# Two attention layers on 8 cores: second layer's weighted sums taken in unsplit fp32 with four column groups, and small changes around them

**Trace summary.** How to read it: one execution, slowest core, us unless ns; L and a number is a source line. 1 busy time by engine, 2 the same in 40 slices (tenths; PEclk the granted TensorE clock), 3 DMA queues, 4 the chain that set the end, 5 groups by cost and what they waited for, 6 DMA issues and landing times.

```text
span 644.8 us, 7619 instructions; the slowest of 8 cores (638.7 to 644.8 us)
## 1 busy us (share of the span) xinstructions
PE 601.5 (93%) x2447; PEld 424.4 (66%) x2447; DVE 478.5 (74%) x762; ACT 514.5 (80%) x1081; POOL 455.5 (71%) x330
## 2 busy tenths in 40 slices
PE   7999899999989999998999999999988999797996
PEld 4776667677758767775867776777655665464552
DVE  1986887988777788677788786477588887787553
ACT  2988889998889998879989888867698877386561
POOL 2276786873738777776878765866788899699480
PEclk9985999999999999999999999999999999899897
DMA  8900000000000000000000000000000000000001
GB/s 236 321 18 1 0 2 0 1 1 1 0 2 0 2 1 1 1 1 0 2 1 1 1 1 0 2 2 0 1 1 1 1 1 11 23 2 16 17 20 45
DMA packets 4999, 11.82 MB, mean 18 GB/s; under 512 B 800, under 2 KB 1120, under 8 KB 4448
## 3 DMA queue, kind: packets, MB, share of 16 engines
q1 hardware_dynamic: 4960, 11.34, 5.5%
HBM read 9.24 MB, written 2.10 MB: 18 GB/s over the span
## 4 chain that ended last, share of the span: by engine, by line
PE 68%; DVE 15%; ACT 11%; issue 4%; DMA 1%; SPq 0%; ACTq 0%
PE mx L505 11%; PE st L533 8%; PE acc_own L553 8%; PE acc_own L554 7%; PE acc_own L555 7%; DVE negmax L947 7%; ACT mx L781 4%; PE acc L568 4%; PE acc L569 4%; PE acc L645 3%; PE acc L646 2%; DVE p_hi L977 2%; DVE nm_cols L961 2%; ACT e_t L815 2%; PE acc L642 2%
## 5 line engine op out<-in xcount | busy, mean ns | idle before, releaser
L446 POOL TENSOR_TENSOR p_lo<-e_t,p_hi 128x512 fp32r<-128x512 f32 x227 | 290.3, 1295 | 122.5 <-DVE p_hi L977 77.2
L947 DVE TENSOR_REDUCE negmax<-mx 128x1 f32<-128x512 f32 x368 | 249.5, 687 | 104.3 <-PE mx L505 102.9
L781 ACT ACTIVATE mx<-mx,negmax 128x512 f32<-128x512 f32 x240 | 160.4, 668 | 40.1 <-DVE negmax L947 36.7
L815 ACT ACTIVATE e_t<-st 128x512 f32<-128x512 f32 x256 | 154.0, 603 | 19.8 <-PE st L533 18.8
L505 PE MATMUL mx<-k_stack,q_stack 96*128 96x512 f32 x368 | 153.7, 426 | 13.8 <-ACT mx L781 12.1
L452 POOL TENSOR_TENSOR p_lo<-e,p_hi 128x1024 fp32r<-128x1024 f32 x51 | 120.9, 2404 | 23.5 <-ACT p_hi L852 13.7
L977 DVE TENSOR_REDUCE p_hi<-e_t 128x512 fp32r<-128x512 f32 x159 | 107.3, 676 | 2.0 <-ACT e_t L815 2.0
L533 PE MATMUL st<-q_stack,k_stack 98*128 98x512 f32 x256 | 104.7, 411 | 3.5 <-ACT e_t L815 2.9
L505 PEld LDWEIGHTS mx<-k_stack,q_stack 96*128 96x128 f32 x368 | 70.3, 191 | 56.7 <-ACT mx L781 29.6
L553 PE MATMUL acc_own<-p_hi,xt_hi 128*128 128x512 f32 x256 | 106.5, 416 | 1.0 <-DVE y L1000 1.0
L554 PE MATMUL acc_own<-p_hi,xt_lo 128*128 128x512 f32 x256 | 101.8, 398 | 0.0
(11 more groups left out here) (130 smaller groups left out, 721.5 us busy)
## 6 DMA issues: line engine op xcount, KB each, us to landing
xt_raw<-in_xt SPq DMA_DIRECT2D x4, 1024.0 KB, 18.2
x_own<-in_x SPq DMA_DIRECT2D x4, 512.0 KB, 10.2
x_oth<-in_x SPq DMA_DIRECT2D x4, 512.0 KB, 10.5
out<-y SPq DMA_DIRECT2D x8, 256.0 KB, 2.4
w_vn_sb<-in_w_vn SPq DMA_DIRECT2D x1, 256.0 KB, 4.9
w_v_sb<-in_w_v SPq DMA_DIRECT2D x1, 256.0 KB, 17.2
w_all_sb<-in_w_all SPq DMA_DIRECT2D x1, 160.0 KB, 2.8
w_fgh_sb<-in_w_fgh SPq DMA_DIRECT2D x1, 96.0 KB, 6.1
```

Source lines behind the costliest of these rows:

```text
L446: eng.tensor_tensor(p_lo[:, t % RING, :], e_t[:, t % RING, :], p_hi[:, t % RING, :].bitcast(F32), ALU.subtract).then_inc(lo_ok["pool"], 1)
L781: eng.activation(row_bank(k), row_bank(k), ACT.Exp, bias=negmax[:, kind, s, c:c + 1], accum_out=lpart[:, kind, s, c:c + 1]).then_inc(rowsu ...
L815: eng.activation(e_t[:, t % RING, :], st[:, t % 2, :], ACT.Exp).then_inc(exp_ok, 1)
L947: eng.tensor_reduce(negmax[:, maxima_of(unit), s, c:c + 1], row_bank(k), AX.X, ALU.max, negate=True)\
```

**Timings so far.**

- median of 3 runs: 647.7 us (lowest 647.07)
- the profiled execution: 646.63 us, span of its slowest core 644.8 us
- spans of the 8 cores: 638.7 to 644.8 us
- busy: PE, DVE, ACT, POOL: 93%, 74%, 80%, 71% of the span
- layer 1's pairs on TensorE: from about 491 us to 634 us

**Task.**

```python
# layer 0: x is (4, 256, 4096) after the reshape, q and k have 32 rows, v has 256
q = einsum('dc,bcn->bdn', q_weight, xf);  k = einsum('dc,bcn->bdn', k_weight, xf)
v = einsum('oc,bcn->bon', v_weight, xf)
attn = softmax(einsum('bdi,bdj->bij', q, k), axis=-1)
x = gamma[0] * einsum('bcj,bij->bci', v, attn) + x
# layer 1: f, g, h have 32 rows, wv is (256, 32)
f = wf x + bf;  g = wg x + bg;  h = wh x + bh
attn = softmax(einsum('bcq,bck->bqk', f, g), axis=-1)
x0 = einsum('bck,bqk->bcq', h, attn)
x = (wv x0 + bv) * gamma[0] + x
```

**Change tried.**

- Layer 1's exponentials are no longer split. Groups of 1 to 5 pairs are multiplied at once: three key tiles in turn go to PSUM rows 0 to 31, 32 to 63 and 64 to 95, each with 32 columns of an fp32 `h_st`. Rows 96 to 127 take a product of ones with a sum of those exponentials, made by GpSimd (a pair's two tiles, `s2`) and, for two pairs in a row, by VectorE (`s4`). There are 128 tile products and 50 of ones. Row tiles all stand ahead of the group's products.
- `xs` has 128 rows, and w_o is stacked three times, which adds the three groups.
- The low part of a maximum is made by two VectorE reductions (the high part negated, then the sum of the whole and that) instead of a subtraction.
- For the last unit of layer 0 (unit 7), `gh0` is added by a second fp32 product into the same bank, not by VectorE.
- `h_st` needs no low part. Seven fp32r products with zeros at the start are two in fp32. The ring of exponentials has ten places, and a few places of the plan are others.

```diff
-WRING = 6
+WRING = 10
+SRING = 6
+def groups_of(i):
+    cuts = {0: [0, 5, 6, 10, SECOND, NW], NOWN - 1: [0, 4, 8, 12, 14, NW]}.get(i, [0, 4, 8, 11, NW])
+    return [list(range(i * NW + a, i * NW + b)) for a, b in zip(cuts, cuts[1:])]
+WGROUPS = [group for i in range(NOWN) for group in groups_of(i)]
+ENDS = {group[-1]: g for g, group in enumerate(WGROUPS)}
+DOUBLED = [group[2 * d - 2 * (len(group) // 3)] for group in WGROUPS for d in range(len(group) // 3)]
...
-WSPLITS = ("aawaacaaaaabaacaccaaacaaaawaaacccaacaacaaawaaadwdaccwacacwawdcdb")
...
 # GpSimd
-                if WLO[w] == "pool":
-                    eng.wait_ge(hi1_ok[WHI[w]], nth(WHI, WHI[w], w))
-                    eng.tensor_tensor(p1_lo[:, w % WRING, :], e1[:, w % WRING, :],
-                                      p1_hi[:, w % WRING, :].bitcast(F32), ALU.subtract).then_inc(lo1_ok["pool"], 1)
+                eng.wait_ge(exp1_ok, w + 1)
+                if w >= SRING:
+                    eng.wait_ge(pv1_done, GROUP_OF[w - SRING] + 1)
...
+                eng.tensor_tensor(s2[:, w % SRING, :], e1[:, w % WRING, 0:QB], e1[:, w % WRING, QB:2 * QB], ALU.add)\
+                   .then_inc(s2_ok, 1)
...
 # TensorE, fold1
-                eng.wait_ge(gsum_ok, 2 * (unit - NOWN + 1))
-                eng.matmul(aux[0:3 * D, 0, :], fold[:, :], y[:, 0, :], start=True, stop=True).then_inc(fgh_psum, 1)
+                eng.wait_ge(gsum_ok, 2 * (unit - NOWN + 1) - (unit == NBLK - 1))
+                if unit == NBLK - 1:
+                    eng.matmul(aux[0:3 * D, 0, :], fold[0:2 * D, :], gh0[:, at(unit - NOWN)], start=True, stop=False)
+                eng.matmul(aux[0:3 * D, 0, :], fold[:, :], y[:, 0, :], start=(unit < NBLK - 1), stop=True)\
+                   .then_inc(fgh_psum, 1)
...
 # TensorE, sums1
-                        eng.matmul(acc[0:HW, 0, :], h_st[:, j, :], p1_hi[:, w % WRING, cols], start=first, stop=False)
-                        mm = eng.matmul(acc[0:HW, 0, :], h_st[:, j, :], p1_lo[:, w % WRING, cols], start=False,
-                                        stop=last)
...
+                for n in range(0, len(tiles), 3):
+                    for place, (v, half) in enumerate(tiles[n:n + 3]):
+                        mm = eng.matmul(acc[place * D:(place + 1) * D, 0, :], h_st[:, (2 * v + half) % KT, :],
+                                        e1[:, v % WRING, half * QB:(half + 1) * QB], start=(opens and n == 0),
+                                        stop=(closes and n + 3 + place >= len(tiles)))
+                    if n // 3 < len(sums):
+                        signal, value, total = sums[n // 3]
+                        eng.wait_ge(signal, value)
+                        mm = eng.matmul(acc[XROWS:P, 0, :], ones[:, :], total, start=(opens and n == 0),
+                                        stop=(closes and n // 3 == len(sums) - 1))
                 mm.then_inc(pv1_done, 1)
...
 # TensorE, start of the program
-            for _ in range(7):
+            for _ in range(2):
                 eng.matmul(mx[:, 0, :], zeros[:, 0:P], zeros, start=True, stop=True)
...
 # TensorE, the loop over pairs
-                for row in rows[:len(rows) // 2]:
+                for row in rows:
                     row_tile(row)
...
-                sums1(w, rows[len(rows) // 2:])
+                if w in ENDS:
+                    sums1(w)
...
 # ScalarE
-            def hi1(w):
-                if WHI[w] == "act":
-                    eng.wait_ge(exp1_ok, w + 1)
-                    eng.activation(p1_hi[:, w % WRING, :], e1[:, w % WRING, :], ACT.Copy).then_inc(hi1_ok["act"], 1)
...
 # VectorE, maximum
-                eng.tensor_tensor(lo, whole, hi.bitcast(F32), ALU.subtract).then_inc(nm_step[kind], 1)
+                eng.tensor_reduce(minus_hi, hi, AX.X, ALU.max, negate=True).then_inc(nm_step[kind], 1)
+                eng.wait_ge(nm_step[kind], 4 * idx + 3)
+                eng.tensor_reduce(lo, parts, AX.X, ALU.add).then_inc(nm_step[kind], 1)
...
 # VectorE, take_sums of layer 0's other half
+                    if unit < NBLK - 1:
+                        eng.wait_ge(gsum_ok, 2 * idx + 1)
+                        eng.tensor_tensor(y[0:2 * D, 0, :], y[0:2 * D, 0, :], gh0[:, at(unit - NOWN)], ALU.add)\
+                           .then_inc(gsum_ok, 1)
...
+            def double(w):
+                n = DOUBLED.index(w)
+                eng.wait_ge(s2_ok, w + 2)
+                if n >= 2:
+                    eng.wait_ge(pv1_done, GROUP_OF[DOUBLED[n - 2]] + 1)
+                eng.tensor_tensor(s4[:, n % 2, :], s2[:, w % SRING, :], s2[:, (w + 1) % SRING, :], ALU.add)\
+                   .then_inc(s4_ok, 1)
```

More of the change, by code:

```diff
@@ L41 @@
 KROWS = STACK + 2
-HW = 2 * D + 1
+XROWS = 3 * D
 LAYER1 = NBLK
@@ L52 @@
 SKEW = 20
-WRING = 6
+WRING = 10
+SRING = 6
 XT_FIRST = 6
 EARLY = ((8, 0, 5, 3, 15, 29),
-         (8, 5, 6, 7, 7, 16),
+         (8, 5, 6, 7, 6, 15),
          (8, 6, 7, 7, 20, 22),
@@ L73 @@
 SLOT = {tile: t for t, tile in enumerate(TILES)}
+def groups_of(i):
[3 more added lines that the diff above has]
+ENDS = {group[-1]: g for g, group in enumerate(WGROUPS)}
+GROUP_OF = {w: g for g, group in enumerate(WGROUPS) for w in group}
+BLOCK_SUMMED = [ENDS[(i + 1) * NW - 1] + 1 for i in range(NOWN)]
+FIRST_SUMMED = ENDS[SECOND - 1] + 1
+DOUBLED = [group[2 * d - 2 * (len(group) // 3)] for group in WGROUPS for d in range(len(group) // 3)]
 def kind_of(unit):
@@ L147 @@
         if own:
[L148 removed]
+            after, js = (unit + 1, (2, 4, 8, 19)) if p + 1 < NOWN else (NBLK - 1, (12, 13, 13, 21))
             for c in range(CT):
@@ L190 @@
         plan("wact", w, "take_sums1", unit)
-    for stage, after in (("turn_l", 0), ("spread_l", 1), ("widen0", 4), ("widen1", 8)):
+    for stage, after in (("turn_l", 0), ("spread_l", 2), ("widen0", 4), ("widen1", 9)):
         plan("wtensor", w + after, stage, unit)
-    for stage, after in (("invert_l", 0), ("normalise", 3), ("finish0", 7), ("finish1", 9)):
+    for stage, after in (("invert_l", 1), ("normalise", 3), ("finish0", 4), ("finish1", 9)):
         plan("wdve", w + after, stage, unit)
@@ L214 @@
 WAYS = {"a": ("act", "pool"), "b": ("act", "dve"), "c": ("dve", "pool"), "d": ("dve", "dve"), "w": ("whole", "whole")}
[L215 to L218, removed]
-WSPLITS = ("aawaacaaaaabaacaccaaacaaaawaaacccaacaacaaawaaadwdaccwacacwawdcdb")
+SPLITS = ("daacbccccccccccccccccadaccccccccccccccacaccaccabccbdbdccbcacccac"
+          "ccdbacacccccacccacccaccaacbbacccacaccccccccccbaaccacacccacaccccc"
+          "ccccacacacccacccacccccacacccacccacccccccacccacacccacbccdccacccad"
+          "cccaawaaaaaaaadacaadbccaaacdbabbaadacacabacaaaabaacdcaacaaaaaaaa")
 HI, LO = zip(*(WAYS[way] for way in SPLITS))
-WHI, WLO = zip(*(WAYS[way] for way in WSPLITS))
 def nth(kinds, kind, t):
@@ L243, in build @@
         ks = sb("k_stack", [P, N], F32R)
-        h_st = sb("h_st", [P, KT, HW], F32R)
+        h_st = sb("h_st", [P, KT, D])
         u_st = sb("u_st", [P, KT, P], F32R)
@@ L253, in build @@
         wl = sb("wl", [P, 2, SUB, NBLK])
-        nm = sb("nm", [P, 2, SUB])
-        nm_again = sb("nm_again", [P, SUB])[:, :]
+        nm_parts = sb("nm_parts", [P, 2, SUB, 2])
+        again_parts = sb("again_parts", [P, SUB, 2])
         lower = sb("lower", [P, SUB])
         decay = sb("decay", [P, SUB])
-        nm_cols = sb("nm_cols", [P, 2, SUB, KROWS], F32R)
+        nm_cols = sb("nm_cols", [P, 2, SUB, KROWS])
         lsum = sb("lsum", [P, 2, SUB])
@@ L266, in build @@
         w_u = sb("w_u", [P, CT, 2 * D])
-        w_o_sb = sb("w_o_sb", [2 * D, C])
+        w_o_sb = sb("w_o_sb", [XROWS, C])
+        ones = sb("ones", [P, D])
         gam = sb("gam", [P, 2])
@@ L288, in build @@
             xt_hi = sb("xt_hi", [P, KT, C], F32R, layer0)
[L289 to L294, removed]
+        e1 = sb("e1", [P, WRING, 2 * QB])
+        s2 = sb("s2", [P, SRING, QB])
+        s4 = sb("s4", [P, 2, QB])
+        xs = sb("xs", [P, QB])
+        first_sums = y[:, 1, :]
         l_inv = sb("l_inv", [P, SUB])
-        x0n = sb("x0n", [2 * D, QB])
+        x0n = sb("x0n", [XROWS, QB])
         st, acc_own = psum("st", 2), psum("acc_own", 2)
@@ L338, in build @@
         fgh_psum, h_rows_ok, fg_hi, fg_ok = sem("fgh_psum"), sem("h_rows_ok"), sem("fg_hi"), sem("fg_ok")
-        h_turned, h_hi_ok, h_ok = sem("h_turned"), sem("h_hi_ok"), sem("h_ok")
+        h_turned, h_ok = sem("h_turned"), sem("h_ok")
         st1_psum, exp1_ok, pv1_done = sem("st1_psum"), sem("exp1_ok"), sem("pv1_done")
-        hi1_ok = {e: sem(f"hi1_{e}") for e in ("act", "dve")}
-        lo1_ok = {e: sem(f"lo1_{e}") for e in ("dve", "pool")}
+        s2_ok, s4_ok = sem("s2_ok"), sem("s4_ok")
         xs_ok, l_turned, l_inv_ok, x0_ok = sem("xs_ok"), sem("l_turned"), sem("l_inv_ok"), sem("x0_ok")
@@ L449, in _ @@
             for w in range(NOWN * NW):
-                if WLO[w] == "pool":
-                    eng.wait_ge(hi1_ok[WHI[w]], nth(WHI, WHI[w], w))
```

(91 more changed lines are left out.)

52 lines of the change are left out of this document (19 added, 33 removed).

**Outcome.** The edit saved 1.8% of the run time.

The kernel after takes 635.1 us (median; 634.3 to 636.4) for 647.4 before: 0.9815 of it, 95% interval 0.9802 to 0.9827. The forecast was 623 us.

The account below looks back on a forecast made before the run. TensorE was taken to set the pace in layer 1's pairs, with GpSimd close behind. 647.7 - 20 (products) - 7 (maxima) + 2.5 (batching) gave about 623 us, 8 times in 10 between 610 and 663.

Parts of the forecast that it names:

- Step one, the products: Layer 1's products on TensorE: 65 us before, 45 after if four column groups run side by side, 20 us less.
- The strongest way to the other side: In layer 1's products only neighbouring column groups overlap: 89 us instead of 65, time about 665; slower by over 2% 0.22.
- Step two, the maxima: VectorE's two subtractions of 4.4 us, ahead of transposes TensorE idles 7.7 us for, become short reductions: 7 us less.
- Step three, what batching costs: Batching layer 1's products makes ScalarE's exponentials come in bursts: 2 to 3 us more.

**Why the forecast gave twice the gain that came.**

**The main cause.** The kernel went from 647.4 to 635.1 us, and 9 to 10 of those 12 us are had without the column groups: the kernel before with nothing but the new low part of the maxima took 637.2 us, 0.9851 of before. The new products do save 16 to 17 of the 20 us forecast, but 13 us are given back in the row tiles and scores around them. They now go at the pace of VectorE's maxima: with those taken over half their columns the kernel after took 626.0 us, 9 less, the largest single effect measured in it. Some of this was there with the old products too: where neither kernel is at half clock, the halving saved 6.2 of 74.2 us with the new products and 2.9 of 78.2 with the old.

**Step one, the products: right, and 3 us short.** The forecast put them at 65 us before and 45 after if four column groups run side by side. TensorE's starts give 65.4 and 48.4 us. The four fp32 products of a pack (three key tiles and one product of ones, in the four column groups) start within 0.02 us and the pack takes 0.87 us, one product's 0.89. The Trainium skill, "TensorE: Matmul & The Clock Gate", section "Part 3: Packing small matmuls", says that matmuls in different column groups run at the same time and reports 2.38 times the speed for three; this trace agrees and shows four, in fp32. The strongest way to the other side, that the two records of each fp32 product would let only neighbours overlap, is refuted: the trace shows the first records of all four together, then the second ones.

**Step two, the maxima: right in kind, too small.** The forecast took off 7 us for two subtractions of 4.4 us that held up the transposes. The measured price was 9 to 10 us. The 7.7 us of waiting went, and with them two dips to half clock of 3.4 us each (a mean of 0.83 over 10 us), just behind the two waits. They stood in the trace of the kernel before and were left out of the sum. The subtraction of four elements a partition was slow because it ended only when GpSimd's two subtractions did, at 596.1 us both, while a reduction beside them took 0.16 us. On one core a second such subtraction came through after the first of GpSimd's two, in 1.99 us, and that core's span was 638.7 us for 643 to 645 on the others. The Trainium skill, "SBUF — State Buffer", section "SBUF: two separate sides", states that VectorE and GpSimd share a pair of ports as an exclusive lock, and that an operation of VectorE with two inputs in SBUF needs it against a GpSimd operation that reads SBUF. This trace agrees: the subtractions were blocked, over two GpSimd operations in a row in 15 of 16 cases, and the reductions weren't.

**Step three, what batching costs: the step that failed.** The products now come in batches of several packs, and the row tiles and scores stand together between them. The forecast gave that 2 to 3 us, for exponentials in bursts. Between the kernel with the old products and new maxima and the kernel after, products fell by 16 us (64.3 to 48.4), row tiles rose by 6.6 (27.0 to 33.6) and scores by 6.7 (32.5 to 39.2): 13 us back. A row tile costs TensorE 0.23 us and VectorE 0.64 (ten maxima in 6.44 us), and there are two banks for them. Before, two products of 0.23 us stood behind each row tile, so TensorE needed about as long as VectorE. Now two scores and two row tiles need 0.92 us of TensorE and 1.29 of VectorE, and TensorE's timeline has them 1.29 and 1.30 us apart. While the products run VectorE idles 2 to 3 us. TensorE's weight loads waited 16.1 us for the maxima, 4.3 before. Of VectorE the forecast looked only at the subtractions; that its total had room (105 us busy of 144) hid that it had none between the batches.

**How much of that pace is new.** The halving of the maxima with the old products left the time as it was (637.0 for 637.2 us), but by chance. In that run a leftover subtraction of 128x4 elements fell beside GpSimd's work and took 4.6 us for 1.0, TensorE stood 3.4 us behind it, and it had 6.8 us at half clock in that part for none. In the middle of the pairs, with 62 of the 84 row tiles and without half clock in any of the four kernels, the halving brought 78.2 us to 75.3 with the old products and 74.2 to 68.0 with the new. So what the maxima cost about doubled with the batches, from 2.9 to 6.2 us there.

**What the 13 us are made of.** By part of the stretch, row tiles and scores rose by 2.5 us in the first 20 key tiles (14.9 to 17.4), by 8.8 in the middle (36.3 to 45.1) and by 1.9 in the last 28 (8.4 to 10.3). The first is the clock: there are no products for the first five pairs, and some 10 us at half clock around 500 us; with the first group cut in two the rise is gone and the kernel took 632.6 us, 2.5 less. Of the middle 8.8, the two halvings give 3.3 to the maxima. A change between packs and whole-array matmuls costs about 0.3 us there and back, of which 0.19 falls on the row tiles and scores; with nine batches there that is some 2 us, an estimate. The rest of the middle, nearly 4 us, is not explained. The last part has no row tiles, and there ScalarE sets a pace: with exponentials of half width as well that part took 25.8 us for 28.2, but only 0.8 us less in the middle. (That whole run took 618.4 us, 7.6 less than with half maxima, and some of this is the clock, as the 10.2 us at half clock of the run with half maxima were gone.)

**What did not hold, and what is open.** I took the batches for the root and expected another order to bring 6 to 10 us. With half of the row tiles between the packs the kernel took 633.7 us, no difference from 635.1 that shows; that order has 36 batches for 16, which pays back by estimate what it could bring. In groups of three pairs, with the first group cut, it took 635.5, 3 more than with the cut alone, and VectorE has nine more sums there. So neither settles what order, length of batch or number of banks would take the pace away. GpSimd's additions took 1.31 us each, 80 us in all, and waited for TensorE 38 us of the 117 from 515 us on, so it wasn't what held the pairs up.

**What to carry to other kernels.**

When a stage's main engine gets faster work, cost the stage anew for every engine between the places where the work now stands, not over the whole: the slack that a second engine has in the mean may lie where it can't be used. A busy share that stays at 94% can hide waits; the distance from one matmul's start to the next shows them. In a change of several parts run the small one alone first: here a reduction for a subtraction of four elements a partition was worth more than what the new products left. And where a change seems to do nothing, compare the two runs part by part: an equal total can be a gain and an unrelated loss.

**What the hardware showed that I had not expected.**

- Four fp32 products in four column groups cost 0.87 us, one 0.89 us, though each goes in two records.
- A subtraction of 128x4 elements took 4.37 us beside GpSimd and a reduction of the same size 0.16 us. In 15 of 16 cases it waited for two GpSimd subtractions in a row, in one for one (1.99 us).
- A wait of 4 us on TensorE cost more than itself: 3.4 us at half clock followed each of the two, and without them the stretch was 5.3 us shorter at the first and 5.2 at the second.
- A pack followed by a whole-array matmul took 1.00 us, and the two row tiles behind it 0.65 for 0.46.
